# Keys, values, queries: another order for the first group of heads in a cross-attention kernel

### What does this kernel compute?

```python
h = rmsnorm(layernorm(x)) * ln_weight
q, k, v = h @ w_q.T, ctx @ w_k.T, ctx @ w_v.T          # 128 x 4096 each
score = einsum("qhd,khd->hqk", q, k) + position_bias
p = softmax(where(mask, score, -inf)); p = where(mask, p, 0)
x = x + layernorm(x) + einsum("hqk,khd->qhd", p, v) @ w_out.T
n = layernorm(x)
logits = n @ route_w.T                                  # 8 experts, the best one is taken
x = x + top_logit * (n @ A[best].T) @ B[best].T         # rank 16
```

### What was edited?

In the first group the list now goes keys, values, queries instead of keys, queries, values, so units 4 to 7 are values and 8 to 11 are queries. The transposes of x come after the first value unit, the transposes of keys after the second, those of queries after the last query unit. The scores of group 0 come after the first key unit of group 1, and their normalisation after the second. The low parts of units 2 and 6 go from GpSimd to VectorE. Exp's table is loaded at the second query unit, and the values of group 0 are copied at the step of their last unit. The mask is loaded after the second query unit and the first bias after the fourth.

```diff
--- before.py
+++ after.py
@@ -55,10 +55,10 @@
         return [(w, g, 0, 2)], [(w, g, 2, 2)]
 
     k, q, v = ([(w, 0, c, 1) for c in range(C)] for w in "kqv")
-    order = k[:2] + [("turn_x",)] + k[2:] + q + [("turn_k", 0)] + v[:2] + [("turn_q", 0)] + v[2:] + [("scores", 0)]
+    order = k + v[:1] + [("turn_x",)] + v[1:2] + [("turn_k", 0)] + v[2:] + q + [("turn_q", 0)]
     for g in range(1, NG):
         (k1, k2), (q1, q2), (v1, v2), (o1, o2) = (pair(w, g - (w == "o")) for w in "kqvo")
-        order += k1 + [("norm", g - 1)] + k2 + q1 + q2 + [("turn_p", g - 1), ("turn_k", g)]
+        order += k1 + ([("norm", g - 1)] + k2 if g > 1 else [("scores", 0)] + k2 + [("norm", 0)]) + q1 + q2 + [("turn_p", g - 1), ("turn_k", g)]
         if g < NG - 1:
             order += v1 + [("heads", g - 1), ("turn_q", g)] + v2 + o1 + [("scores", g)]
             order += o2 if g < NG - 2 else []
@@ -81,7 +81,7 @@
 
 
 POOL_HIGHS = set()
-FIRST_POOL_HIGHS, FIRST_POOL_LOWS = set(), {2, 6}
+FIRST_POOL_HIGHS, FIRST_POOL_LOWS = set(), set()
 DVE_HIGHS, FIRST_DVE_HIGHS = {("o", 2)}, set()
 
 
@@ -260,9 +260,9 @@
                 if m == 0:
                     sp.dma_start(ln_scale[:], ln_weight).then_inc(ln_scale_loaded, 16)
                     sp.dma_start(x_in[:], x).then_inc(x_loaded, 16)
+                if unit == ("q", 0, 1, 1):
+                    sp.dma_start(mask_in[:], mask).then_inc(mask_loaded, 16)
                 if unit == ("q", 0, 3, 1):
-                    sp.dma_start(mask_in[:], mask).then_inc(mask_loaded, 16)
-                if unit == ("k", 1, 2, 2):
                     load_bias(0)
                 if unit[:3] == ("v", unit[1], 0) and unit[1]:
                     load_bias(unit[1])
@@ -317,7 +317,7 @@
                     for m in lows_at(UNIT_NO[step]):
                         if m in POOL_LOW_NO:
                             low_unit(m)
-                if step == ("v", 0, 1, 1):
+                if step == ("q", 0, 3, 1):
                     pool.wait_ge(mask_ready, 1)
                     masked_bias(0)
                 if step[0] == "v" and step[1] and step[2] == 0:
@@ -412,16 +412,14 @@
                     for m in highs_at(UNIT_NO[step]):
                         if m in ACT_HIGH_NO and m >= FIRST_UNITS:
                             round_unit(m)
-                    if step == ("k", 0, 1, 1):
+                    if step == ("q", 0, 1, 1):
                         nc.scalar.activation(warm[:, 1:2], ident[:, 0:1], ACT.Exp)
                     if step[0] in "kq" and UNIT_NO[step] == LAST_UNIT_NO[step[:2]]:
                         move_rows(step[0], step[1])
-                    if step[0] == "v" and step[1] and UNIT_NO[step] == LAST_UNIT_NO[step[:2]]:
+                    if step[0] == "v" and UNIT_NO[step] == LAST_UNIT_NO[step[:2]]:
                         move_values(step[1])
                 elif step[0] in ("turn_k", "turn_q"):
                     move_turned(step[0][-1], step[1])
-                    if step == ("turn_q", 0):
-                        move_values(0)
                 elif step[0] == "turn_x":
                     high_x()
                 elif step[0] == "scores":
@@ -556,7 +554,7 @@
                             round_unit(m)
                         if m in DVE_LOW_NO and m >= FIRST_UNITS:
                             low_unit(m)
-                    if step == ("k", 0, 2, 1):
+                    if step == ("v", 0, 0, 1):
                         low_x()
                     if step == ("q", 0, 3, 1):
                         make_mask()
```

### What did one profiled run look like?

How to read it: one execution, slowest core, us unless ns; L and a number is a source line. 1 busy time by engine, 2 the same in 40 slices (tenths; PEclk the granted TensorE clock), 3 DMA queues, 4 the chain that set the end, 5 groups by cost and what they waited for, 6 DMA issues and landing times.

```text
span 138.5 us, 2202 instructions; the slowest of 8 cores (137.6 to 138.5 us)
## 1 busy us (share of the span) xinstructions
PE 128.2 (93%) x701; PEld 106.7 (77%) x701; DVE 116.6 (84%) x237; ACT 105.9 (76%) x202; POOL 18.6 (13%) x28
## 2 busy tenths in 40 slices
PE   5965899959999999999999999999999999999881
PEld 5953487738887888888888878888888888978870
DVE  0349689789988999799979998999798899999672
ACT  4329999499989896979797849988998698685330
POOL 3003303040003000300120021000920060000000
PEclk9999999999999999999999999999999999999999
DMA  4399999999999999999999999999999997000002
GB/s 138 108 340 292 311 305 335 339 353 349 327 342 335 324 286 310 327 311 347 360 331 337 339 346 341 329 290 285 327 338 331 308 319 267 19 0 0 0 0 76
DMA packets 12682, 37.13 MB, mean 268 GB/s; under 512 B 1664, under 2 KB 1920, under 8 KB 12672
## 3 DMA queue, kind: packets, MB, share of 16 engines
q1 hardware_dynamic: 12672, 37.00, 81.6%
HBM read 36.73 MB, written 0.26 MB: 267 GB/s over the span
## 4 chain that ended last, share of the span: by engine, by line
PE 46%; DVE 28%; ACT 9%; DMA 6%; issue 6%; SPq 2%; POOL 1%; DVEq 0%; ACTq 0%
DVE low L469 19%; PE project_bank L632 8%; PE project_bank L634 8%; PE project_bank L633 8%; DMA raw<-in_weights 6%; ACT probs L370 4%; PE score_bank L705 3%; ACT high L342 3%; PE out_bank L648 3%; PE heads_bank L728 3%; PE turn_bank L681 3%; PE out_bank L644 2%; PE out_bank L645 2%; DVE probs L490 2%; DVE high L463 2%
## 5 line engine op out<-in xcount | busy, mean ns | idle before, releaser
L469 DVE TENSOR_TENSOR low<-raw,high 128x1024 fp32r<-128x1024 f32 (+1 forms) x70 | 79.1, 1163 | 7.1 <-ACT high L342 6.7
L342 ACT CAST high<-raw 128x1024 fp32r<-128x1024 f32 (+1 forms) x64 | 59.2, 953 | 8.6 <-DMA raw<-in_weights 6.4
L632 PE MATMUL project_bank<-high,ct_high 128*128 128x512 f32 x64 | 26.8, 419 | 1.5 <-DVE low L469 1.5
L634 PE MATMUL project_bank<-high,ct_low 128*128 128x512 f32 x64 | 25.1, 392 | 0.0
L633 PE MATMUL project_bank<-low,ct_high 128*128 128x512 f32 x64 | 25.0, 391 | 0.0
L286 POOL TENSOR_TENSOR probs<-bias_in,mask_add 128x512 f32<-128x512 f32 x8 | 12.2, 1528 | 81.0 <-DMA bias_in<-in_bias 81.0
L370 ACT ACTIVATE probs<-probs,neg_max 128x128 f32<-128x128 f32 x32 | 12.5, 391 | 6.4 <-DVE neg_max L480 6.4
L632 PEld LDWEIGHTS project_bank<-high,ct_high 128*128 128x128 f32 x64 | 12.1, 188 | 3.8 <-DVE low L469 2.0
L632 PE MATMUL project_bank<-high,xt_high 128*128 128x512 f32 x32 | 13.0, 406 | 1.4 <-DVE low L469 1.0
L634 PEld LDWEIGHTS project_bank<-high,ct_low 128*128 128x128 f32 x64 | 12.0, 188 | 2.7
L633 PEld LDWEIGHTS project_bank<-low,ct_high 128*128 128x128 f32 x64 | 12.1, 189 | 1.9
(11 more groups left out here) (115 smaller groups left out, 182.9 us busy)
## 6 DMA issues: line engine op xcount, KB each, us to landing
raw<-in_weights SPq DMA_DIRECT2D x56, 512.0 KB, 18.0
raw<-in_weights SPq DMA_DIRECT2D x16, 256.0 KB, 7.7
bias_in<-in_bias SPq DMA_DIRECT2D x8, 256.0 KB, 17.9
router_sb<-in_router SPq DMA_DIRECT2D x1, 272.0 KB, 17.2
ct_in<-in_ctx_t SPq DMA_DIRECT2D x1, 256.0 KB, 2.8
x_in<-in_x SPq DMA_DIRECT2D x1, 256.0 KB, 6.4
lora_sb<-in_lora_b SPq DMA_DIRECT2D x1, 256.0 KB, 18.8
out<-y SPq DMA_DIRECT2D x2, 128.0 KB, 1.8
```

The lines of the kernel that those rows point to most:

```text
L342: nc.scalar.copy(high[:, m % SPLIT_SLOTS, columns(m)], raw[:, m % RAW_SLOTS, columns(m)]).then_inc(act_high, 1)
L469: nc.vector.tensor_tensor(low[:, n, cols], raw[:, m % RAW_SLOTS, cols], high[:, n, cols].bitcast(F32), ALU.subtract).then_inc(dve_low, 1)
L632: nc.tensor.matmul(project_bank(w, g)[:], rows_high[:, c, :], w_high, start=(c == 0), stop=False)
L634: last = nc.tensor.matmul(project_bank(w, g)[:], rows_low[:, c, :], w_high, start=False, stop=(c == C - 1))
```

### What were the times without the change?

| what | before |
|---|---|
| device time, median of three runs | 142.14 us |
| device time of the profiled execution | 140.6 us |
| its span (slowest core) | 138.5 us |
| TensorE matmul busy | 128.2 us (93%) |
| VectorE busy | 116.6 us (84%) |
| ScalarE busy | 105.9 us (76%) |
| GpSimd busy | 18.6 us (13%) |
| HBM read | 36.73 MB |
| DMA share of 8 to 12 us, 40 to 54 us | 1.03, 0.99 |
| TensorE busy of 26 to 40 us, 40 to 54 us | 12.54 of 14 us, 14.00 of 14 us |
| TensorE, longest idle stretches after 6 us | 1.54 us until 10.61, 1.43 us until 13.00, 1.00 us until 28.90 |

### Did it help?

Change in run time: +12.9%.

| | before | after |
|---|---|---|
| device time, median of five runs each | 142.12 us | 159.46 us |
| ratio, 95% interval | | 1.129 (1.122 to 1.136) |
| device time of the profiled execution | 140.6 us | 159.46 us |
| its span (slowest core) | 138.5 us | 157.6 us |
| TensorE matmul busy | 128.2 us | 145.2 us |

The account below looks back on a forecast made before the run. It took TensorE's work plus earlier idle time to bound the kernel, with the weight stream setting the pace until about 31 us. Late query rows add about 4 us, a clock fall 1 us: 147.0 us, range 144.0 to 149.5.

Parts of the forecast that it names:

- the first cause: First group: ScalarE rounds unit 15 before it copies the query rows, so TensorE waits some 7 us with their transposes.
- At 28.2 us, after some 7 us of idle time.: Query rows of the first group: unit 15 landing at 26.54, rounding 1.05 and copy about 0.6 put them at 28.2 us.
- That unit begins at 33.7 us, 4.8 later, and the sum is about +4.: TensorE unit that began at 28.90 us starts 4.8 us later; vanishing later idle gives back 0.5 to 1.
- The granted clock may fall for a while; I add 1 us.: TensorE after the long idle stretch: the granted clock may fall for a while, priced at 1 us.
- the end of the sum: Whole kernel: about +4 us for the late rows plus 1 us for the clock, giving 147.0 us.
- its rivals: Strongest: unit 15 lands long before 26.5 us, short wait, about 141 us; chance 0.04 faster, 0.05 within 1%.
- forecast early gain: First twelve units: one GpSimd low part less beside x's normalisation and TensorE kept fed may finish them about 1 us sooner.

### Why was the prediction wrong?

**The direction and the first cause were right.** The main cause of the 17.3 us is that the change lets ScalarE copy the query rows of the first group only behind its roundings of later units, and TensorE, which needs them next, stands idle for 5.1 to 5.8 us; behind that the granted clock falls, on pairs of cores to 0.81 for the rest of the kernel. The kernel before with this one copy made late, and nothing else changed, took 161.53 us against 141.39. The changed kernel with rows and turned queries copied early has more than half of its cores back at 138 to 139 us, though its device time, 143.8 to 147.3 us in three executions and 156.2 in one, stays above that of before.

**"At 28.2 us, after some 7 us of idle time."** The forecast let ScalarE wait for the load of unit 15 (the units are the pieces in which the weights are loaded), round it and then copy the rows. The rows were there at 26.9 us on core 4, after 5.3 us. The step leaned on the load of unit 15 landing at 26.54 us, as on core 0 of the kernel before. That core was the exception: the other seven of the same profile began this rounding at 23.98 to 25.52 us, for instance core 5:

```profile
23.98 1.06 ACT L342 CAST high<-raw 128x1024 fp32r<-128x1024 f32 x1 [0.26 <-DMA raw<-in_weights]
```

In the changed kernel ScalarE rounded units 14 and 15 from 24.41 us one right behind the other with no wait on core 4, so both had landed by about 25.4 us. Two roundings and the load of Exp's table (1.28 us, and 0.20 for the activation that calls for it), which the change put in that very place, made up most of the delay. The forecast had not counted the table load.

**"That unit begins at 33.7 us, 4.8 later, and the sum is about +4."** The unit meant is number 15, behind the transposes, three units and the scores. It began at 34.22 us on core 4, with some of the work ahead of it at the half clock. The cost of the late rows without any loss of clock is read from the kernels in which TensorE's wait was filled with 24 matmuls and the clock stayed at or near 1.00: median spans of 141.4 us (real data) and 141.9 us (zeros), against about 138 before. That is 3 to 4 us, close to the forecast.

**"The granted clock may fall for a while; I add 1 us."** It fell to 0.50 on all cores and stayed there until 29.6 to 32.4 us. On core 4 TensorE works from 26.92 to about 30.7 us at half speed, which is an estimated 1.9 us lost (half of that time); on the four cores that never got to 0.81 the same reckoning gives 1.8 to 3.0 us. The cores after that are not at 0.81 have a median span of 145.1 us, 3 to 4 us more than with the wait filled; part of it is later waits, of 0.8 to 1.9 us on these four cores of the profiled execution, for the low parts of the heads. The term had the right sign and a third of its size.

**The step that failed is the end of the sum: it took the clock as 1.00 for the rest of the kernel.** At 34 to 37 us in the profiled execution, 7 to 11 us after TensorE had started again, two pairs of cores went to 0.81 and stayed there until the matmuls ended. Over all five executions, the cores at 0.81 stand at 157.2 us against 145.1 on the others, so this is 12 us for the metric, the largest of the three terms, and it came in all five executions. The range up to 149.5 us had no room for it. Nothing in the profile of before shows this level, and the forecast named no such case among its rivals. Without it the forecast would have looked better than it was: the slowest core not at 0.81 took 145.2 to 146.5 us in the five executions, and with the 2 us that the device time lies above the slowest span this is an estimated 147 to 149 us, next to the forecast 147.0. That would have been partly luck, since the wait was taken too long and the clock term too small.

**What brings the 0.81** is settled only in part. Shown: the late rows alone bring it (30 of 32 cores of the kernel before with this copy late); it needs no stretch at 0.50 (46 transposes of the identity put into TensorE's wait held 1.00 and it still came, in six of six executions). On that same chip 58 transposes, which left at most 0.5 us idle, brought it in one of four, and 18 matmuls on real data, which left 1.0 to 2.4 us before the restart, in five of six; the 46 transposes had left 0 to 1.3 us, and 0.9 to 1.3 on the four cores that fell in the profiled execution. So the idle piece right before the restart seems to matter more than the kind of the filling. Two more fillings, 24 matmuls on real data and 24 on zeros, left at most 0.7 and 1.1 us and brought it in none of four each, but on two other chips. Whether the data or the length of the dense work that follows matters is therefore open. Not explained: with 23 transposes 2.6 to 4.3 us stayed idle and it came once in five, and with the rows copied early but their turned copy late, so that 2.4 to 3.3 us of idle time came one unit later, in none of four. In both the clock was at 0.50 for several microseconds on most cores, but so it was in the changed kernel. Nor is it explained that it came in one of four executions with rows and turned queries early. A rule for when a pair falls can't be given from these runs.

**The other parts of the change** won nothing. The first twelve units were finished at a median of 21.2 us over the eight cores, against 22.0 before, so most of the forecast early gain of "about 1 us" was there. But the changed kernel with rows and turned queries copied early, with all other parts in it, stays at 138.7 us of median span, no less than before. It has a new wait for the first probabilities of 1.6 to 2.5 us, where before had at most 0.8; that this is what used up the gain is likely and not separately shown.

### What carries over to other kernels?

When units are renumbered, look at every engine's program order for what now stands in front of a copy that the next engine waits for: "round ahead, then move" is harmless when the next weights have landed and the consumer has other work, and costs TensorE the time of all that stands in front when the copy is the only thing between two stages. When a forecast leans on the moment at which one load lands, read it on all cores and not on the slowest alone: here it was 26.5 us on one and 24.0 to 25.5 us on the seven others. An idle stretch of TensorE in a kernel that runs dense on all eight cores is not priced by its length; here 5.3 us cost 17. Read the granted clock core by core, also long behind the stall, before any busy time is compared.

### What did the runs show of the hardware?

- The granted clock has a level of 0.81 here that starts some 6 to 11 us after the restart and lasts until the matmuls end; it takes both cores of a pair (0 and 1, 2 and 3, 4 and 5, 6 and 7), not always the whole die. Core spans at it were 153 to 160 us, against 137 to 149 on all others.
- Filling a wait of 5.3 us with transposes kept the clock at 1.00 through it (46 of them, no 0.50 there on any core), yet 23 of them did not (0.50 again on six of eight cores).
- VectorE can be held up while GpSimd works. In the profiled execution before, a one-column VectorE operation took 1.25 us beside a GpSimd low part of 1.27 us; after, with no such low part, it took 0.16. On core 6 after, a VectorE low part took 2.20 us beside GpSimd's 1.84 us of bias work, against 1.23 alone, and TensorE then waited 1.76 us for the low part of the heads.
